# Sums of the attentions carried in ahead of the softmax's exponential, and one weight-folding unit moved from the Hadamard feed-forward to the start of the next stage

**Profile.** How to read it: one execution, slowest core, us unless ns; L and a number is a source line. 1 busy time by engine, 2 the same in 40 slices (tenths; PEclk the granted TensorE clock), 3 DMA queues, 4 the chain that set the end, 5 groups by cost and what they waited for, 6 DMA issues and landing times.

```text
span 337.8 us, 4874 instructions; the slowest of 8 cores (324.7 to 337.8 us)
## 1 busy us (share of the span) xinstructions
PE 298.7 (88%) x1844; PEld 201.2 (60%) x1844; DVE 160.3 (47%) x383; ACT 117.4 (35%) x278; POOL 40.6 (12%) x57
## 2 busy tenths in 40 slices
PE   4889569999999598899999999897999988999973
PEld 2565358797676234574566576585677776776621
DVE  3387602388772656233051222313886224735475
ACT  2027212124772452231443233242322234840321
POOL 1344991000000200000000000001000000002010
PEclk9699969999999789858999999999899998999999
DMA  6997996149400999816777816740489600000000
GB/s 134 304 327 130 264 287 218 47 111 269 125 2 1 297 195 335 300 25 216 272 265 243 294 48 188 268 164 2 118 264 310 195 0 0 3 2 0 0 3 16
DMA packets 20144, 52.68 MB, mean 156 GB/s; under 512 B 3414, under 2 KB 5816, under 8 KB 19512
## 3 DMA queue, kind: packets, MB, share of 16 engines
q1 hardware_dynamic: 19816, 52.00, 50.8%
q10 hardware_dynamic: 304, 0.36, 0.5%
HBM read 52.22 MB, written 0.13 MB: 155 GB/s over the span
## 4 chain that ended last, share of the span: by engine, by line
PE 71%; DVE 9%; SPq 7%; DMA 6%; ACT 3%; issue 3%; POOL 1%; DVEq 0%; ACTq 0%
PE PS L449 28%; PE PS L1399 8%; SPq L90 6%; DMA ring_fold<-in_x1down 6%; PE PS L857 3%; PE PS L1051 2%; PE PS L1057 2%; PE PS L981 2%; PE PS L944 2%; PE PS L1037 2%; PE PS L1392 2%; PE PS L813 2%; PE PS L1261 2%; PE PS L346 1%; PE PS L1865 1%
## 5 line engine op out<-in xcount | busy, mean ns | idle before, releaser
L449 PE MATMUL PS<-ring_stream,xnT 128*128 128x352 f32 (+1 forms) x136 | 55.8, 557 | 0.0
L449 PEld LDWEIGHTS PS<-ring_stream,xnT 128*128 128x128 f32 x136 | 27.1, 203 | 20.2 <-issue 14.4
L152 POOL TENSOR_TENSOR ln_rstd<-ln_var_eps,consts 128x1 f32<-128x1 f32 x13 | 7.2, 551 | 221.9 <-DVE ln_var_eps L133 193.2
L1399 PE MATMUL PS<-ring_stream,at_PT 128*128 128x256 f32 (+1 forms) x118 | 28.0, 380 | 0.0
L1517 DVE SCALAR_TENSOR_TENSOR f_h<-PS,f_p,f_sg 128x176 f32<-128x176 f32 (+1 forms) x24 | 11.7, 514 | 34.1 <-PE PS L449 33.9
L1865 PE MATMUL PS<-zeros 128*128 128x512 bf16 x77 | 22.0, 400 | 2.5 <-DVE zeros L2080 1.2
L1399 PEld LDWEIGHTS PS<-ring_stream,at_PT 128*128 128x128 f32 (+1 forms) x118 | 21.3, 191 | 2.2
L1436 ACT ACTIVATE f_sg<-PS 128x352 f32<-128x352 f32 (+1 forms) x17 | 8.9, 526 | 33.9 <-PE PS L449 30.2
L128 DVE BATCH_NORM_STATS2 ln_stats<-PS 128x6 f32<-128x256 f32 x10 | 4.3, 432 | 30.5 <-PE PS L1057 12.6
L1172 DVE TENSOR_REDUCE la_nmx<-PS 128x2 f32<-128x514 f32 x16 | 11.1, 692 | 11.5 <-PE PS L981 11.5
L813 PE MATMUL PS<-ring_fold 128*64 128x256 f32 x64 | 10.9, 446 | 5.7 <-DMA ring_fold<-in_x1down 5.4
(11 more groups left out here) (315 smaller groups left out, 558.5 us busy)
## 6 DMA issues: line engine op xcount, KB each, us to landing
ring_stream<-in_f1stream SPq DMA_DIRECT2D x24, 512.0 KB, 5.2
ring_stream<-in_f2stream SPq DMA_DIRECT2D x18, 352.0 KB, 4.6
ring_stream<-in_x1wide SPq DMA_DIRECT2D x8, 448.0 KB, 5.1
ring_stream<-in_f2stream SPq DMA_DIRECT2D x9, 384.0 KB, 4.5
ring_fold<-in_x1down SPq DMA_DIRECT2D x4, 640.0 KB, 14.8
ring_fold<-in_x3down SPq DMA_DIRECT2D x8, 320.0 KB, 6.7
ring_wide<-in_x3wide SPq DMA_DIRECT2D x8, 320.0 KB, 7.6
ring_fold<-in_x3narrow SPq DMA_DIRECT2D x8, 288.0 KB, 7.9
```

The source lines that it names most:

```text
L449: mm = pe.matmul(out, lhsT, rhs, start=(n == 0), stop=(n == len(pairs) - 1))
L1399: mm = pe.matmul(self.total, self.hT[0:cw, n % 2, i, :], w[0:cw, i * D:(i + 1) * D], start=False, stop=(n == self.N - 1 and i == len(self. ...
```

**Starting point.**

| | us |
|---|---|
| time before, median of 2 runs | 340.15 (339.77 to 340.53) |
| the profiled execution's own time | 339.65 |
| its span, slowest core (core 0) | 337.8 |
| spans of cores 0 to 7 | 337.8, 324.9, 335.5, 327.7, 337.3, 332.7, 337.1, 324.7 |
| TensorE busy, core 0 | 298.7 (88%) |
| VectorE, ScalarE, GpSimd busy, core 0 | 160.3, 117.4, 40.6 |
| mean granted TensorE clock of cores 0 to 7, share of full speed | 0.939, 0.967, 0.950, 0.964, 0.942, 0.946, 0.950, 0.967 |
| granted clock on core 0 at 38 to 40, 42 to 45, 45 to 47, 47 to 50, 50 to 54 us | 1.00, 0.50, 0.50, 0.72, 1.00 |
| granted clock at 140 to 155 us, core 0 and core 1 | 0.54, 1.00 |

**Reference program.**

```python
# layer 0: causal cross attention, gated recurrence, Hadamard feed-forward
x = x + _L0_xattn_ref(_layernorm(x), ctx_512, ...)      # kernel: x0
x = x + _L0_attn_ref(_layernorm(x), ...)                # kernel: a0
x = x + _L0_ffn_ref(_layernorm(x), ...)                 # kernel: f0
# layer 1: latent cross attention, sparse attention, experts
x = x + _L1_xattn_ref(_layernorm(x), ctx_512, ...)      # kernel: x1
x = x + _L1_attn_ref(_layernorm(x), ...)                # kernel: s1 (similarity), a1
x = x + _L1_ffn_ref(_layernorm(x), ...)                 # kernel: f1
...                                                     # x2 m2 f2, x3 a3 q3

def _L0_ffn_ref(...):      # f0
    x = fwht(x * SU_ug) / SCALE
    x_up = x @ W_up.T * (Wscale_ug[:INTER] * SCALE)
    x_gate = x @ W_gate.T * (Wscale_ug[INTER:] * SCALE)
    x = silu(x_gate) * x_up
    x = fwht(x * SU_dp) / SCALE
    return x @ W_down.T * (Wscale_dp * SCALE)

def _L1_xattn_ref(...):    # x1, its end: the kernel multiplies w_kc_kv and Wo beforehand (the fold)
    ctx_c = einsum('bhsl,bld->bhsd', attn, kv_r)
    ctx_lat = einsum('bhsd,hkd->bhsk', ctx_c, w_kc_kv)
    return ctx_lat.reshape(Bv, Sv, H * K) @ Wo.T

def _L1_attn_ref(...):     # a1, its end
    ao = einsum('bhij,bhjd->bhid', softmax(scores), v)
    return xn_input + ao @ Wout.T + bout
```

**Modification.** Three edits. In every attention (x0, a1, x2, a3) the carry of the residual and the two output biases are issued after a wait for the shifted scores and ahead of the wait for the exponential; for x2 and a3 the zero products are split anew between the two places (4 and 1 become 2 and 3; 3 and 1 become 1 and 3), with the same total. The third unit of x1's fold (unit 2) leaves the point `f0.products`, which lay between f0's Hadamard products and its gate products, for a new point `x1.norm` ahead of x1's layer norm, on TensorE and on ScalarE. In that layer norm the six zero products become two, both after the variance.

```diff
--- before.py
+++ after.py
@@ -195,7 +195,7 @@
         self.g, self.r, self.group, self.NH, self.HD, self.w, self.kv = g, r, group, heads, hd, w, kv
         self.hmask, self.mask, self.bias = hmask, mask, bias or {}
         self.own = kv is None
-        self.idle = {2: (4, 1, 2), 3: (3, 1, 2)}.get(r, (0, 0, 0))
+        self.idle = {2: (2, 3, 2), 3: (1, 3, 2)}.get(r, (0, 0, 0))
         self.KR, self.KC = (P, 2) if self.own else (DC, 1)
         self.A = heads * hd
         self.FC = max(1, self.A // P)
@@ -331,12 +331,17 @@
             pe.wait_ge(s["v_spread"], 2 * r + 2)
         if not self.own:
             g.fill_tensor(pe, self.group + ".scores")
+        pe.wait_ge(s["shifted"], r + 1)
+        g.carry(pe, self.total, self.kept, self.resid)
+        if "v" in bias:
+            pe.matmul(self.total, bias["v"][0:R, 0:1].to_broadcast([R, P]), w["o"][0:R, 0, :], start=False, stop=False)
+        if "o" in bias:
+            pe.matmul(self.total, g.ones[0:1, 0:P], bias["o"][0:1, :], start=False, stop=False)
         g.warm(pe, self.idle[0], 0)
         pe.wait_ge(s["exped"], r + 1)
         for c in range(self.TC):
             mm = pe.transpose(self.psT[:, c * P:(c + 1) * P], self.sc[:, c * P:(c + 1) * P], g.ident)
         mm.then_inc(s["turned"], 1)
-        g.carry(pe, self.total, self.kept, self.resid)
         g.warm(pe, self.idle[1], 0)
         pe.wait_ge(s["p_kept"], r + 1)
         pe.wait_ge(s["v_spread"], 2 * r + 2)
@@ -353,10 +358,6 @@
         for m in range(FC):
             mm = pe.transpose(g.PS[0:R, 0, m * P:(m + 1) * P], self.ao[:, m * R:(m + 1) * R], g.ident)
         mm.then_inc(s["o_turned"], 1)
-        if "v" in bias:
-            pe.matmul(self.total, bias["v"][0:R, 0:1].to_broadcast([R, P]), w["o"][0:R, 0, :], start=False, stop=False)
-        if "o" in bias:
-            pe.matmul(self.total, g.ones[0:1, 0:P], bias["o"][0:1, :], start=False, stop=False)
         pe.wait_ge(s["o_kept"], r + 1)
         for m in range(FC):
             mm = pe.matmul(self.total, self.aoT[:, m, :], w["o"][0:R, m, :], start=False, stop=(m == FC - 1))
@@ -664,7 +665,6 @@
                             [(self.signed[:, c + half * c, :], g.xnT[:, c, :]) for c in range(2)])
         mm.then_inc(s["turned"], 1)
         g.carry(pe, self.total, self.kept)
-        g.fill_tensor(pe, "f0.products")
         pe.wait_ge(s["kept"], 5)
 
         def down(j):
@@ -698,7 +698,6 @@
         a.wait_ge(s["turned"], 5)
         a.activation(self.hx[:, :, :].rearrange("p c n -> p (c n)"), g.PS[:, 4, 0:D], ACT.Copy,
                      scale=1.0 / (16.0 * self.SC)).then_inc(s["kept"], 1)
-        g.fill_scalar(a, "f0.products")
         a.wait_ge(s["scaled"], 2)
         for j in range(self.J):
             a.wait_ge(s["gate"], j + 1)
@@ -904,7 +903,7 @@
     def __init__(self, g, r, fold, rope):
         self.g, self.r, self.rope, self.fold = g, r, rope, fold
         self.Qm, self.Dm, self.slot = fold.Qm, fold.Dm, {}
-        self.s, self.ln = g.la, LayerNorm(g, counts=(2, 2, 2, 0) if rope is not None else None)
+        self.s, self.ln = g.la, LayerNorm(g, counts=(0, 0, 2) if rope is not None else None)
         self.q0, self.NQ = (0, 4) if r == 0 else (4, 2)
         self.kept, self.total = g.adds, g.PS[:, 0, 0:D]
         g.adds += 1
@@ -912,6 +911,8 @@
 
     def tensor(self, pe):
         g, s, U, V = self.g, self.s, 8 * self.r, 4 * self.r
+        if self.rope is not None:
+            g.fill_tensor(pe, "x1.norm")
         self.ln.tensor(pe)
         if self.rope is None:
             g.fill_tensor(pe, "x3.start", "late")
@@ -1082,6 +1083,8 @@
         g, s, U, V = self.g, self.s, 8 * self.r, 4 * self.r
         if self.rope is None:
             g.preload(a, ACT.Exp)
+        else:
+            g.fill_scalar(a, "x1.norm")
         self.ln.scalar(a)
         if self.rope is None:
             g.fill_scalar(a, "x3.start", "late")
@@ -1825,7 +1828,7 @@
 
 
 
-FILL = {"a0.gates": ("x1", 0, 1), "a0.scan": ("x1", 1, 2), "f0.products": ("x1", 2, 3), "x1.start": ("x1", 3, 4),
+FILL = {"a0.gates": ("x1", 0, 1), "a0.scan": ("x1", 1, 2), "x1.norm": ("x1", 2, 3), "x1.start": ("x1", 3, 4),
         "s1.start": ("x3", 0, 2), "a1.scores": ("x3", 2, 3), "f1.start": ("x3", 3, 4), "x2.start": ("x3", 4, 5),
         "x2.scores": ("x3", 5, 6), "m2.start": ("x3", 6, 7), "m2.gates": ("x3", 7, 8), "f2.start": ("x3", 8, 9),
         "x3.start": ("x3", 9, 10)}
```

**Predicted.** TensorE was taken to bound the kernel where the change acts. Core 0 would fall to about 328 us, core 4 to 331, core 5 to 330; with some 1.9 us between span and time, 332.0 us, 8 in 10 between 327.5 and 337.0.

**Effect.** New time over old: 0.9888, so faster.

| | before | after |
|---|---|---|
| time, median, us | 339.51 (337.96 to 340.75) | 335.22 (333.77 to 343.29) |
| ratio after/before, 95% interval | | 0.9888 (0.9853 to 0.9924) |
| spans of cores 0 to 7, profiled run, us | 337.8, 324.9, 335.5, 327.7, 337.3, 332.7, 337.1, 324.7 | 330.2, 328.9, 332.9, 331.2, 333.0, 331.0, 335.2, 335.1 |
| mean of the eight spans | 332.2 | 332.2 |

The change makes the kernel 1.1% faster, about 3.8 us by the ratio, which leaves disturbed runs out. The slowest core came down, but cores 1, 3 and 7 went up, and in these two profiled runs the mean of the eight cores is the same. That equality is chance: in seven runs of the kernel before and four of the changed one on another chip, the mean of the eight spans fell from 333.8 to 331.0 us, and the longest span of a run from 338.3 to 333.2 us on average.

A forecast was written before the change was run, and what follows sets the result against it.

The forecast's parts named there:

- the wait that the change took off: In f0 on core 0, TensorE waits 5.37 us for the third x1down block; moving the unit was to remove this.
- The sum for core 0: In f0 on core 0: 5.4 us of wait, 2.0 us of products, about 1.0 us of slow clock; 8.4 us together.
- the term of the clock: f0's first products on core 0 were to gain about 1.0 us of slow clock; x1's norm would run at full clock.
- The bound by the other cores: The slowest core sets the time, so not all 8.4 us count: core 4 about 331 us, core 5 about 330.
- The clock after a1: TensorE's clock after a1, 0.54 on core 0 but 1.00 on core 1, may move by some us either way.
- 1.6 less 0.25 us: In a1, biases moved into the exponential's idle time free about 1.6 us, less 0.25 us by which they overrun it.
- The overrun: In a1, the moved biases were to run 0.25 us past the idle time of the exponential.
- a gain of at most 0.2 us for x2 and a3: In attentions x2 and a3, moving the carry and biases was to give at most 0.2 us.
- The unit at x1's norm costs little: At x1's norm, the unit's eight products take 1.08 us at full clock, replacing zero products over idle time.
- The way to no gain: x1, starting 8 us earlier, waits for its own weights and the stall returns: about 338.5 us; within 2% had 0.33.

**Why the prediction was right in direction and range, and too hopeful by 3 us.**

Forecast were 332.0 us, a range of 327.5 to 337.0, and 0.65 for faster by over 2%. Measured were 335.22 us and 1.1% (ratio 0.9888, 0.9853 to 0.9924): faster, inside the range, and about half of the gain.

**The main cause is the wait that the change took off, as forecast.** Before, TensorE reached the fold's third unit in f0 before its weights had landed; core 0 waited 5.37 us and then ran at the halved clock. f0's stretch, norm to norm, fell from 23.6 to 16.2 us on core 0, and from 21.5 to 16.2 us on core 4. With the unit left in place and only its transfer queued earlier, the kernel took 333.58 us, 0.9814 of before; with the unit moved and the attentions left alone, 333.66 us, 0.982. Both were measured on one chip. Two unlike ways to remove the wait give the same time, so it is the wait and not the new place that counts.

**The sum for core 0 was 8.4 us (wait 5.4, products 2.0, slow clock 1.0), and 7.4 us came in f0.** The step that failed is the term of the clock: f0's end and x1's norm were taken to run at full clock. On the chips of both measurements of the whole change all eight cores fell to a granted clock of 0.81 at 46 to 49 us, in the middle of dense products without a pause: eight gate and up products took 1.24 us instead of 1.05, the fold's eight 1.28 us instead of 1.08. Where no 0.81 came, with the fold alone moved, core 0's f0 stretch was 15.55 us, a gain of 8.1 us and within 0.4 us of the sum; 0.2 us of the rest is that the first sixteen products gained 0.8 us at full clock and not 1.0 (2.72 against 1.89 us to the product that follows them). The Trainium skill, page "TensorE: Matmul & The Clock Gate", section "Seeing it yourself", states a limiter of peak current that brings a die to 13/16 of its clock, 0.8125, when three or more of its cores run dense products at once. The traces agree with the level, 0.81. On the die they agree in f0 of the changed kernel, where it lasted 9 us on all of cores 0 to 3 and 15 us on all of cores 4 to 7; they do not in the kernel before, where only cores 4 and 5 of their die showed it (core 4: 0.81 from 53 to 67 us).

**What the 0.81 cost.** On core 6, the slowest in the profile of the changed kernel, it came twice, at 48 to 63 us and at 158 to 174 us. Set against core 0 of a kernel with the same instructions, f0's activations at zero and no 0.81, f0 took 16.3 us instead of 15.5, x1 49.6 instead of 48.7, and f1 60.0 instead of 57.7: 0.8 + 0.9 + 2.3 = 4.0 us of its span of 335.2. That loss in these stages is shown. It is not the loss of the median, for this profiled run took 336.99 us and the median is 335.22. The kernel with f0's activations at zero took 332.69 and 332.67 us, one run each on two other chips, so by it 0.81 accounts for at most 2.5 of the 3.2 us that were missing; with the fold alone moved the kernel took 333.66 us (0.982 of before) on the chip whose profiles have no 0.81 and 334.48 us (0.9837) on one whose profiles have it, which is 0.8 us and within the measurement. So the size of its share stays open, and so does why it comes on one chip or in one run and not in the next. It does not need the new place of the unit: a kernel with all products in their old places and only the transfer queued earlier fell to 0.81 at 45 to 48 us too, in a run slowed to 358.61 us, in which the clock also stood at half for much longer than elsewhere.

**The bound by the other cores was seen, but taken from fixed cores.** Core 4 was put at about 331 us and core 5 at 330; they came to 333.0 and 331.0. Core 6, which had waited 4.51 us and had a span of 337.1, was not priced at all, and it became the slowest at 335.2: besides the 0.81 it spent 1.7 us more in a0 and over 1 us more in f2 than before. Such steps come and go from run to run in both kernels. Here x3 takes 29.1 or 30.7 us, f2 mostly 40.5 or 41.5, and a0 mostly 11.7 or some 13 us, and the kernel's time is that of the core on which most of them meet. With the wait gone and no 0.81 in its profile, the kernel with the fold alone moved still took 333.66 us and not 332.0 (its profiled run took 332.03 us, the others 333.1 to 334.3). Which cores wait is not fixed either: in another run of the kernel before, core 0 did not wait at all (332.0 us) and core 1 was the slowest (339.3 us).

**The clock after a1, named as open "either way", went against the fast cores.** Core 1 never waited, and it went from 324.9 to 328.9 us; f1 accounts for that, 53.6 to 57.9 us. Its half-clock stretch after a1 was some 7 us long before (132.6 to 139.4 us), ending ahead of f1's products, and about 14 us after (133.4 to 147.0 us). That is more than chance would easily give: over all profiles, 11 of 48 cores had the short stretch with the sums in their old places, and none of 40 with the sums moved. It leaves the waiting cores where they were, so it costs little in the slowest core, but once no core waits all cores are near the slowest. The link to the moved sums is a count over profiles; how they would lengthen the stretch is not shown.

**a1: forecast 1.6 less 0.25 us, measured 1.1 us.** The biases left the path as computed: 2.26 us between the turned result and the last products became 0.78, a gain of 1.5 us. The overrun was under-sized. After the change the exponential ended at 128.60 us, but the moved sums kept TensorE until 129.34, 0.7 us past it, where before the turning had started 0.15 us after the exponential; they can only start when the fold's products ahead of them are done at 127.06 us, and the two biases take 0.6 us each.

**a3: forecast a gain of at most 0.2 us for x2 and a3, measured a loss of 0.65 us in a3.** The same overrun, and here no gain against it. Timeline of core 0 after:

```profile
305.72 0.63 ACT L382 ACTIVATE at_sc<-at_sc 128x512 f32<-128x512 f32 x1 [4.04 <-DVE at_sc L430]
305.97 0.59 PE L1861 MATMUL PS<-X,consts 128*128 128x256 f32 x2
306.49 0.69 PE L339 MATMUL PS<-w_a3bo,consts 1*128 1x256 f32 x2
307.12 0.39 PE L1868 MATMUL PS<-zeros 128*128 128x512 bf16 x1
307.35 0.60 PE L343 MATMUL PS<-consts,at_sc 128*128 128x128 f32 x4
```

and the same place on core 0 before:

```profile
314.38 0.63 ACT L381 ACTIVATE at_sc<-at_sc 128x512 f32<-128x512 f32 x1 [4.04 <-DVE at_sc L429]
314.62 0.81 PE L1865 MATMUL PS<-zeros 128*128 128x512 bf16 x3
...
315.26 0.60 PE L337 MATMUL PS<-consts,at_sc 128*128 128x128 f32 x4
```

The exponential of a3 lasts 0.63 us. Carry, bias and one zero product last 1.4 us, so the turning starts 1.0 us after the exponential's end (307.35 - 306.35), and before it started 0.25 us after. The bias had cost next to nothing where it stood, under ScalarE's copy. With the sums alone moved the kernel took 339.72 us, 0.9977 of before (0.995 to 1.0005): a1's gain and a3's loss, with the longer half-clock stretch on some cores, leave nothing that can be measured.

**The unit at x1's norm costs little: nearly right.** The zero products it replaces were free, but a wait came that the forecast had not priced. Starting x1's norm earlier brings it into GpSimd's rotation of the context. Timeline of core 1 with the fold's unit alone moved:

```profile
50.62 1.28 POOL L772 TENSOR_TENSOR KVT<-KVT,kv_rT 128x514 f32<-128x514 f32 x1
...
51.85 0.55 POOL L152 TENSOR_TENSOR ln_rstd<-ln_var_eps,consts 128x1 f32<-128x1 f32 x1
...
52.46 0.49 PE L168 MATMUL PS<-consts,ln_rstd 128*128 128x128 f32 x2 [0.34 <-POOL ln_rstd L152]
```

The variance was ready at 51.17 us (VectorE's line ends there), and GpSimd took it up at 51.85. From the statistics to x1's first product it was 3.20 us on this core, against 2.68 us on core 1 before. That is nearly all of the 0.53 us by which its x1 is longer at full clock too (48.65 against 48.12 us).

**The way to no gain did not occur.** x1's own weights were in time: with the fold alone moved x1's stretch was 48.7 us against 48.1 before, and no stall of 8 us returned.

**What to carry to other kernels.**

Before a filler is put under a wait, compare its length with that wait in each place where the helper is used: the same edit won 1.1 us in a1 and lost 0.65 us in a3, whose exponential is 0.63 us long. A wait on a transfer inside a stage that does not need it can be taken off by moving the consumer or by queuing the transfer earlier; both gave 0.98 here, and the second is a line. In a kernel timed by its slowest core, removing a wait that hits some cores can win at most about the distance to the cores it misses, so read the spans of all cores, in more than one run, before promising the length of the wait.

**What the runs showed of the hardware that was not expected.**

- A third level of TensorE's granted clock, 0.81, that comes without any pause of the engine. In both profiles of the changed kernel, and in one with the fold alone moved, it starts at 46 to 49 us, a few microseconds into f0's dense products, on all eight cores, and lasted 9 to 10 us on the four cores of one die and 15 us on those of the other. Later it came again on some cores and not on others, mostly from 154 to 159 us on, for 3 to 15 us. In one run slowed to 358.61 us it lasted until 208 us, with half-clock stretches in between.
- It depends on the chip and the moment. On one chip none of four profiles showed it; on another both did; on a third one of three did.
- The half-clock stretch after a1 starts 31 to 34 us after a1's norm in nearly all profiles at otherwise full clock, but its length varies: mostly about 14 us, on 11 cores about 7 us, and on four about 10 us. The short one is worth 4 us of f1 (53.6 against 57 to 58 us), and it was seen only with the attentions' sums in their old places.
